# A fused block of feed-forward, recurrence and mixture of experts: another order of the recurrence, the shared tiles and the routing sends

### What does this kernel compute?

```python
def reference(x, cond, ...):                 # x: 2 x 1024 x 256
    x = x + ffn(adaln(x, cond))              # first layer, quantized weights, gelu
    # second layer: gated recurrence, then mixture of experts
    f, i = sigmoid(x @ W_f.T + b_f), sigmoid(x @ W_i.T + b_i)
    s = f + i + EPS
    info = i / s * (x @ W_h.T + b_h)
    log_cumprod = cumsum(log(f / s + EPS), axis=1)
    padded = concatenate([zeros, log_cumprod], axis=1)
    hidden = cumsum(exp(log_cumprod[:, -1:] - padded[:, :-1]) * info, axis=1)
    hidden = hidden + exp(log_cumprod) * cond[:, None, :]
    out = swiglu(hidden, shared_gate_up, shared_down)        # I = 938
    probs = softmax(hidden @ gate_weight.T)                  # 8 experts
    top_p, sel = top_k(probs, 2)
    top_p = top_p / (sum(top_p) + 1e-8)
    for e in range(8):                                       # cw: top_p by expert
        out = out + cw[..., e:e+1] * swiglu(hidden, gate_up[e], down[e])
    return x + out
```

### What does the change do?

- Recurrence: the gates of batch 0's four pieces are made first, with the shared weight units split between them; then all its logarithms, scans and exponentials. The division by the gate sum is no longer an exponential and a product: GpSimd takes the sum's logarithm off inside the exponent (`less_sum`). Batch 1's gate sums and logarithms move from tiles 0 and 1 to ahead of tile 0.
- The logits of batch 0 move from ahead of `recurrence(7)` to TensorE's place behind the products of tile 0; rows 4 to 7 move from ahead of tile 0 into tile 2. Logits of batch 1 and the choice of experts move up a tile each.
- The maxima and splits of experts 0 and 1 move from tiles 6 to 15 into tiles 10 to 16, by tables. Their maximum over the partitions is a TensorE transpose and a spreading matmul instead of GpSimd's all-reduce.
- Sends: 16 at tile 9 and 16 at tile 10, in place of 8 at each of tiles 9 to 12.
- ScalarE's and VectorE's first five routed tiles are written out, ahead of the loop.

```diff
-
-BESIDE = {6: [(0, 0), (0, 1)], 8: [(0, 2)], 10: [(0, 3)], 11: [(1, 0), (1, 1)], 12: [(0, 4)], 13: [(1, 2)],
-          14: [(1, 3)], 15: [(1, 4)]}
 FIRST_LATE = 2
 SPLIT_TO = ROUTED + E - FIRST_LATE
+
+
+MAXIMA = {10: ((0, 0, 1), (0, 0, 0), (0, 1, 1)), 11: ((0, 1, 0), (1, 0, 1), (1, 1, 1)), 12: ((1, 0, 0), (1, 1, 0))}
+OWN = {11: 0, 12: 1}
+HIGH_AT = {13: (((0, 0), (0, 1)), (), ((0, 2), (0, 3))), 14: (((0, 4),), ((0, 5),), ((0, 6), (0, 7))),
+           15: ((), ((1, 0), (1, 1)), ((1, 2), (1, 3))), 16: (((1, 4),), ((1, 5),), ((1, 6), (1, 7)))}
+LOW_AT = {13: ((), ((0, 0),), ((0, 1), (0, 2))), 14: (((0, 3),), ((0, 4),), ((0, 5), (0, 6))),
+          15: (((0, 7),), ((1, 0),), ((1, 1), (1, 2))), 16: (((1, 3),), ((1, 4),), ((1, 5), (1, 6), (1, 7)))}
 HALVES = SEQ // BLK
 
 
...
-LOGITS, CHOOSE, WEIGH, PLACE = 6, 7, 8, 9
-LOGITS_AT = ((2, 0), (6, D))
+SENDS = {9: range(0, T), 10: range(T, TOPK * T)}
+
+
+SCANS = (0, 1)
+ROWS = {2: 4, 5: 8, 7: 12}
+EXPS = 2
+TERMS = (3, 4)
+TURN = (5, 7)
+LOGITS, CHOOSE, WEIGH, PLACE = 5, 6, 8, 9
+LOGITS_AT = (6, D)
+
 
 
...
-            def times_inverse(batch, c):
+            def less_sum(batch, c):
 
                 m = batch * DC + c
                 t = slice(batch * SEQ, (batch + 1) * SEQ)
-                pool.wait_ge(scaled, HALVES * (m + 1))
-                pool.wait_ge(inv_ready, m + 1)
-                G.tensor_tensor(cand[:, c, t], cand[:, c, t], igate[:, c, t], ALU.mult).then_inc(info_ready, 1)
-
-            for batch in range(BATCH):
-                for c in range(DC):
-                    m = batch * DC + c
-                    for n in (HALVES * m + 1, HALVES * m + 2):
-                        b, _ = rec_at(n - 1)
-                        t = slice(b * BLK, (b + 1) * BLK)
-                        pool.wait_ge(gates_done, n)
-                        G.tensor_tensor(cand[:, c, t], cand[:, c, t], igate[:, c, t], ALU.mult).then_inc(scaled, 1)
-                    if batch == 0:
-                        times_inverse(batch, c)
+                pool.wait_ge(logs_run, 2 * m + 2)
+                G.tensor_tensor(fgate[:, c, t], fgate[:, c, t], gsum_whole(batch, c), ALU.subtract)\
+                    .then_inc(info_ready, 1)
+
+            def times_gate(n):
+
+                b, c = rec_at(n)
+                t = slice(b * BLK, (b + 1) * BLK)
+                pool.wait_ge(gates_done, n + 1)
+                G.tensor_tensor(cand[:, c, t], cand[:, c, t], igate[:, c, t], ALU.mult).then_inc(scaled, 1)
+
+            for n in range(DC * HALVES):
+                times_gate(n)
+            for c in range(DC):
+                less_sum(0, c)
+            for n in range(DC * HALVES, NB * DC):
+                times_gate(n)
 
...
-                if k in (2, 3):
-                    times_inverse(1, k - 2)
+                if k in SCANS:
+                    less_sum(1, SCANS.index(k))
                 if k >= 2:
                     pool.wait_ge(meta_ready, k - 1)
                     add(k - 2, (k - 2) % RING)
-                for e, step in BESIDE.get(k, ()):
-                    if step == 1:
-                        full_max(e + 1)
                 if k == PLACE:
                     pool.wait_ge(route_ready, 1)
...
-            def inverse(batch, c):
-
...
-                A(igate[:, c, t], gsum_whole(batch, c), ACT.Exp, scale=-1.0).then_inc(inv_ready, 1)
-
...
-                act.wait_ge(logs_run, 2 * m + 2)
+                act.wait_ge(info_ready, m + 1)
                 A(fgate[:, c, t], fgate[:, c, t], ACT.Exp).then_inc(exps_ready, 1)
 
...
             def drain_rows(t0):
 
                 for t in range(t0, t0 + 4):
-                    act.wait_ge(rowt_done, t0 + 4)
+                    act.wait_ge(rowt_done, t - t % 2 + 2)
...
-            for n in range(2):
-                gates(n)
-                drain_x1r(n)
-            weight_high(SHARED_SLOT, 0, (0,))
-            logs(0, 0)
+            gates(0)
+            drain_x1r(0)
+            weight_high(SHARED_SLOT, 0, (0, 1))
+            gates(1)
+            drain_x1r(1)
+            weight_high(SHARED_SLOT, 0, (2, 3))
             gates(2)
             drain_x1r(2)
-            weight_high(SHARED_SLOT, 0, (1,))
-            inverse(0, 0)
+            weight_high(SHARED_SLOT, 0, (4, 5, 6))
             gates(3)
             drain_x1r(3)
-            logs(0, 1)
+            for c in range(DC):
+                logs(0, c)
             exps(0, 0)
-            inverse(0, 1)
-            weight_high(SHARED_SLOT, 0, (2,))
+            weight_high(SHARED_SLOT, 0, (7,))
             gates(4)
             drain_x1r(4)
-            weight_high(SHARED_SLOT, 0, (3,))
             exps(0, 1)
-            weight_high(SHARED_SLOT, 0, (4, 5))
             for n in (5, 6):
                 gates(n)
                 drain_x1r(n)
-            weight_high(SHARED_SLOT, 0, (6, 7))
             drain_rows(0)
             gates(7)
             drain_x1r(7)
-            drain_rows(4)
+            for c in range(DC):
+                logs(1, c)
...
+            def high_at(k, place):
+
+                for e, n in HIGH_AT.get(k, ((), (), ()))[place]:
+                    weight_high(e, e + 1, (n,))
+
...
+                if k in ROWS:
+                    drain_rows(ROWS[k])
                 if k >= 1:
...
                     act.wait_ge(consts, 12)
                 norm_h(k)
-                for e, step in BESIDE.get(k, ()):
-                    high_step(e, step, 2)
-                if k == LOGS:
-                    for c in range(DC):
-                        logs(1, c)
-                    for c in range(DC):
-                        inverse(1, c)
+                high_at(k, 2)
                 if k == EXPS:
                     for c in range(DC):
                         exps(1, c)
...
-            for steps, splits in (((ROUTED, SPLIT_TO), True), ((SPLIT_TO, LAST), False)):
+            for u in range(RING):
+                routed(ROUTED, u, True, first=True)
+            for steps, splits in (((ROUTED + 1, SPLIT_TO), True), ((SPLIT_TO, LAST), False)):
                 with act.Fori(*steps) as q:
                     for u in range(RING):
...
             add_gates(0)
             weight_scales(0)
+            low_halves(SHARED_SLOT, 0, (0,))
             add_gates(1)
-            low_halves(SHARED_SLOT, 0, (0,))
-            run_logs(0, 0)
+            low_halves(SHARED_SLOT, 0, (1, 2, 3))
             add_gates(2)
-            run_logs_back(0, 0)
-            low_halves(SHARED_SLOT, 0, (1,))
+            low_halves(SHARED_SLOT, 0, (4, 5, 6))
             add_gates(3)
-            run_logs(0, 1)
-            run_logs_back(0, 1)
-            low_halves(SHARED_SLOT, 0, (2,))
+            for c in range(DC):
+                run_logs(0, c)
+                run_logs_back(0, c)
             sum_terms(0, 0)
-            low_halves(SHARED_SLOT, 0, (3, 4))
+            low_halves(SHARED_SLOT, 0, (7,))
             sum_terms(0, 1)
-            low_halves(SHARED_SLOT, 0, (5, 6, 7))
             dve.wait_ge(consts, 12)
-            make_rows(0)
-            keep_logits(0)
-            take_shared_meta(0)
-            make_rows(4)
-
+            V.tensor_copy(out_wgt[:, 0:T], winv[:, 1, 0:1].to_broadcast([P, T]))
+            V.tensor_copy(dst[:, 0:T], rowid[:])
+            for n in (4, 5):
+                add_gates(n)
+            make_rows(0, 2)
+            for n in (6, 7):
+                add_gates(n)
+            make_rows(2, 2)
...
             for k in range(T):
                 times_up(k, k == 0)
-                if k + 1 < T:
-                    take_shared_meta(k + 1)
-                else:
+                if k + 1 == T:
                     take_meta(T, 0, (xin_ready[0], 16), scales_of(T))
-                beside = BESIDE.get(k, ())
-                for e, step in beside:
-                    if step == 0:
-                        dve.wait_ge(ld_exp[e], 16)
-                    weight_step(e, step, 0)
-                for n in SUMS.get(k, ()):
-                    add_gates(n)
+                low_at(k, 0)
+                if k == 1:
+                    keep_logits(0)
                 if k in SCANS:
                     run_logs(1, SCANS.index(k))
                 h_scales(k)
-                if k == LOGITS:
-
-                    make_rows(T // 2)
-                    for e, step in beside:
-                        weight_step(e, step, 1)
+                low_at(k, 1)
+                if k == LOGITS + 1:
                     keep_logits(1)
-                if k == TURN[1]:
-                    make_rows(T // 2 + 4)
-                if k not in EARLY_LOW and k != LOGITS:
-                    for e, step in beside:
-                        weight_step(e, step, 1)
                 if k >= 1:
                     low_h(k - 1)
                 if k in SCANS:
                     run_logs_back(1, SCANS.index(k))
                 if k in TERMS:
                     sum_terms(1, TERMS.index(k))
-                if k in EARLY_LOW:
```

(163 more changed lines are left out.)

12 lines of the change are left out of this document (1 added, 11 removed).

### What did one profiled run look like?

The page is one execution under the profiler, slowest core; times in us unless marked ns, Lnnn a source line. Parts: engine busy times, 40 slices in busy tenths (PEclk is TensorE's granted clock), DMA queues, the critical chain, the costliest instruction groups (busy, mean ns, idle before and its releaser), DMA issues.

```text
span 702.9 us, 12620 instructions
## 1 busy us (share of the span) xinstructions
PE 619.5 (88%) x3728; PEld 386.2 (55%) x3729; DVE 469.1 (67%) x982; ACT 479.0 (68%) x690; POOL 187.9 (27%) x206
## 2 busy tenths in 40 slices
PE   5696989668958899879589999999999999999994
PEld 2342434245435476546356666666666666666663
DVE  2898986793637796786356785767768676743331
ACT  2698937992587636677456978778787886866661
POOL 2060001420015201177722232222222222222222
PEclk9898999866879889999979999999999999999998
DMA  8970013010001163122376626211211212121112
GB/s 290 371 281 0 1 61 139 30 46 16 0 1 16 14 235 121 16 83 90 93 254 193 201 32 199 36 30 30 36 31 30 30 30 37 30 30 23 17 16 22
DMA packets 25872, 56.48 MB, mean 80 GB/s; under 512 B 3024, under 2 KB 22096, under 8 KB 24432
## 3 DMA queue, kind: packets, MB, share of 16 engines
q1 hardware_dynamic: 16320, 44.47, 18.0%
q0 software_dynamic: 9520, 11.61, 10.8%
HBM read 37.18 MB, written 18.89 MB: 80 GB/s over the span
## 4 chain that ended last, share of the span: by engine, by line
PE 62%; DVE 14%; ACT 9%; issue 7%; POOL 5%; DMA 2%; POOLq 0%; SPq 0%; ACTq 0%; DVEq 0%
PE ps L1406 28%; PE ps L1429 15%; PE ps L1440 5%; POOL moved_rows L574 5%; PE ps L1324 4%; PE ps L1359 3%; PE ps L1298 2%; PE ps L1375 2%; DVE weight_slots L940 2%; DVE weight_slots L1032 1%; DVE work L1173 1%; PE ps L1397 1%; DVE weight_slots L936 1%; DVE h_T L1196 1%; DVE weight_slots L933 1%
## 5 line engine op out<-in xcount | busy, mean ns | idle before, releaser
L1406 PE MATMUL ps<-weight_slots,xT 128*128 (+1 forms) x1320 | 281.3, 370 | 15.6 <-ACT xT L736 14.3
L1406 PEld LDWEIGHTS ps<-weight_slots,xT 128*128 128x128 f16 x1320 | 130.6, 99 | 147.7 <-ACT xT L736 13.8
L549 POOL DMA_INDIRECT out_rows<-yb,idx x55 | 87.1, 1584 | 309.3 <-ACT yb L732 241.6
L1429 PE MATMUL ps<-weight_slots,h_T 128*128 (+1 forms) x1155 | 140.3, 278 | 10.6 <-DVE h_T L1199 10.6
L1429 PEld LDWEIGHTS ps<-weight_slots,h_T 128*128 128x128 f16 x1155 | 112.2, 99 | 27.2 <-DVE h_T L1199 6.2
L1173 DVE TENSOR_TENSOR work<-work,ps 128x938 f32<-128x938 f32 x55 | 62.2, 1131 | 85.2 <-PE ps L1406 60.6
L1196 DVE TENSOR_TENSOR h_T<-ps,h_T 128x896 f16<-128x896 f32 x55 | 59.9, 1089 | 52.2 <-ACT h_T L740 52.0
L727 ACT ACTIVATE work<-work 128x938 f32<-128x938 f32 x55 | 54.1, 984 | 41.9 <-DVE work L1173 41.9
L736 ACT ACTIVATE xT<-ps 128x512 f16<-128x512 f16 x55 | 32.8, 597 | 67.3 <-PE ps L1397 67.0
L676 ACT ACTIVATE weight_slots<-weight_slots,wscale (+1 forms) x72 | 64.3, 893 | 4.9 <-DVE weight_slots L959 3.9
L959 DVE SCALAR_TENSOR_TENSOR weight_slots<-weight_slots,wscale (+2 forms) x63 | 65.3, 1038 | 3.0 <-ACT weight_slots L676 0.6
(11 more groups left out here) (197 smaller groups left out, 686.1 us busy)
## 6 DMA issues: line engine op xcount, KB each, us to landing
weight_slots<-in_experts SPq DMA_DIRECT2D x9, 2900.0 KB, 10.9
moved_rows<-weight_slots SPq DMA_DIRECT2D x1, 5070.0 KB, 31.4
xin<-moved_rows SPq DMA_DIRECT2D x39, 130.0 KB, 2.1
weight_slots<-in_x_t SPq DMA_DIRECT2D x4, 512.0 KB, 6.9
out_rows<-work SPq DMA_DIRECT2D x16, 128.0 KB, 1.8
weight_slots<-in_w_in_t SPq DMA_DIRECT2D x1, 1024.0 KB, 11.3
weight_slots<-in_w_out SPq DMA_DIRECT2D x1, 1024.0 KB, 11.6
out_rows<-yb,idx POOLq DMA_INDIRECT x55, 3.8
```

The costliest lines, as they stand in the source:

```text
L549: G.indirect_dma_start(out, bass.IndirectOffsetOnAxis(ap=idx[:, u:u + 1], axis=0), yb[:, u, :], None, compute_op=ALU.add).then_inc(added, 16)
L1406: ins = M(bank(2 * which + b, 0, HALF), xT[:, part, c, :], Wh[:, bass.ds(at + (a + low * I + b * HALF), HALF)], start=(c == 0 and part == ...
L1429: M(bank(6, 0, D), h_T[:, part, c, :], Wh[:, bass.ds(at + (a + low * DU), D)], start=(c == 0 and part == 0 and low == 0), stop=False)
```

### How long did it take before?

| | |
|---|---|
| time, median of 3 runs (range) | 707.47 us (707.45 to 707.67) |
| the profiled execution: its time, its span | 704.69 us, 702.9 us |
| mean granted TensorE clock | 0.937 |
| busy share of the span | PE 88%, PEld 55%, DVE 67%, ACT 68%, POOL 27% |
| the chain that ended last | PE 62%, DVE 14%, ACT 9%, issue 7%, POOL 5%, DMA 2% |

### Faster or slower?

New time over old: 1.0064, so slower.

| | before | changed |
|---|---|---|
| time, median of 20 runs (range) | 706.55 us (704.91 to 709.61) | 711.34 us (707.72 to 714.47) |
| ratio to the kernel before | | 1.0064, 95% interval 1.0048 to 1.0080 |
| span of the profiled execution | 702.9 us | 711.8 us |

A forecast was written before the change was run, and what follows sets the result against it. Tiles were taken as bound by TensorE, except three stretches before the routed tiles; gains of 6 + 4 + 3, about 13 us, gave 695 us, 8 in 10 between 685 and 705, faster 0.85.

The forecast's parts named there:

- Routed tiles keep their pace: In the routed tiles, after the first routed rows reach TensorE: pace unchanged, so no gain or loss was counted there.
- the 13 us of the forecast: Whole kernel: the summed gain, 6 us ahead of tile 0, 4 us by tile 9 and 3 us from the sends.
- Sends in two runs are about 7 us shorter: From first send to first routed rows: two or three adds and one all-reduce leave from between sends, about 7 us.
- Ahead of tile 0, 6 us sooner: Chain ahead of tile 0: logits and rows 4 to 7 leave, batch 1's logarithms come in; about 6 us sooner.
- batch 0's rows, forecast 3 us sooner: Ahead of tile 0: later gates, earlier scans and fewer ScalarE table changes bring batch 0's rows about 3 us sooner.
- Ten us sooner by tile 9: Start of tile 9: 6 us gained ahead of tile 0 plus 4 us more by tile 9.
- the 4 us forecast between tiles 0 and 9: Tiles 0 to 9: lost logarithms, inverses, table loads and maxima outweigh logits added in tile 0; 4 us sooner.
- Three to five us lost in tiles 10 to 16: Tiles 10 to 16: maxima, TensorE's waits for them and ScalarE's weight splits cost 3 to 5 of the sends' 7 us.
- the strongest way to a slower kernel that the forecast named: Tiles 11 to 16 lengthen some 15 us beyond the sends and logits fill the first tiles: 712 us; slower 0.11.

### Why was the forecast wrong?

The forecast was 695 us against 707.47 us: 6 us ahead of tile 0, 4 us up to tile 9, 7 us from the sends less 3 to 5 us lost in tiles 10 to 16, and routed tiles at their old pace. Measured were 711.34 us beside 706.55 us of the kernel before, ratio 1.0064 (1.0048 to 1.0080).

**The main cause** is a load on GpSimd that the change moved from where nobody waited to where all engines wait. Where GpSimd goes over from element-wise products to an all-reduce, it changes its configuration, and then nothing runs on it for about 6 us (5.91 us ahead of expert 2's all-reduce); that stretch is what is called the load here. Before, this came in tile 6, with expert 0's all-reduce (10.1 us from the configuration to its start, with no engine waiting). The change took the all-reduces of experts 0 and 1 off GpSimd, so the first one became expert 2's, in tile 18, where VectorE waits for its result with tile 17's values still to be split, and TensorE behind that. VectorE's wait grew from 1.2 to 10.2 us, and TensorE stood for 7.14 us and then had a granted clock of 0.50 for some 4 us. With one all-reduce of a constant added in tile 4, and nothing else changed, the kernel took 704.24 us, 7.1 us less, ratio to the kernel before 0.9959 (0.9942 to 0.9976): faster, not slower. The trace before held the price, 6.09 us of idle time ahead of an all-reduce in the first layer, but the forecast had no term for it. The Trainium skill says of this on the page GPSIMD Engine Reference, section 2.1 Instruction dispatch, that the first call to a freshly loaded kernel pays a load of approximately 6 us that no instruction of the profile shows. This case's 5.91 us in the changed kernel, and 6.08 to 6.47 us in the runs with edits, agree; the 10.1 us before do not, for a reason that no run here shows.

**Routed tiles keep their pace: the step that failed.** The forecast ended its sum at the first routed tile. At tile 18 the changed kernel was still 2.0 us ahead of the kernel before, by the starts of the product; at tile 20 it was 8.4 us behind, and it stayed there. What the first routed tiles wait for, the scale of expert 2 that GpSimd makes in its own order, behind the output adds, stood at nothing in the sum. That one wait took whatever came before it: with the maxima of experts 0 and 1 moved so that TensorE waited less for them, tile 18 began 11.1 us sooner than in the kernel before (370.79 instead of 381.90), near the 13 us of the forecast, and tile 19 4.2 us later (394.53 instead of 390.38), because VectorE now waited 16.7 us for that scale.

**Sends in two runs are about 7 us shorter: right, and no gain.** From the first send's start to the last one's took 42.3 us (295.21 to 337.51) instead of 50.4 us (299.26 to 349.63). But GpSimd also issues the adds, and the kernel issues an add only when the one before it has landed: seven of them now stood behind the last send instead of five, and the add of tile 15 was issued at 383.24 us, no sooner than before (382.38), although the last send was over 12 us sooner. With eight sends at each of four tiles put back alone the kernel took 706.09 us, 5.3 us less, as the add of tile 15 and the all-reduce behind it then came 4.6 and 4.4 us sooner. With that and the early all-reduce together it took 702.54 us, ratio 0.9942 (0.9921 to 0.9963). The two gains do not add up (8.8 us, not 7.1 and 5.3 us), since the load and the late adds stand one behind the other ahead of the same all-reduce; either one undone takes the kernel back to the time of the kernel before, or below it. And in the kernel before, the two runs of sends alone made it slower, 709.03 us, ratio 1.0053 (1.0033 to 1.0073), there because expert 1's all-reduce stood behind them and VectorE waited 19.1 us for it. So the forecast counted as a gain what costs time in either kernel: a shorter stretch of sends is a longer wait for everything else in GpSimd's order.

**Ahead of tile 0, 6 us sooner: mis-sized.** The first copy of transposed rows came 1.7 us sooner (174.07 instead of 175.80). The logits did leave the path, and the logarithms came in, as forecast. But batch 0's rows, forecast 3 us sooner, began to be turned 2.9 us later (157.90 instead of 154.98): VectorE's scans now follow one another behind all gates of the batch, and VectorE was busy for 9.93 and 9.62 us of the two stretches of 10 us from 140 to 160 us, as it had been before (9.93 and 9.71 us), so VectorE had no idle time out of which the scans could come sooner. About 1 us of these differences is not the change's: the all-reduce of the shared weights' maximum, ahead of all that was moved, started 1.07 us later in the execution that was traced (110.16 instead of 109.09), so counted from there the first copy came 2.8 us sooner.

**Ten us sooner by tile 9: 4.1 us measured** (285.28 instead of 289.33; 5.1 us counted from that all-reduce), so of the 4 us forecast between tiles 0 and 9, 2.3 us came.

**Three to five us lost in tiles 10 to 16: mis-sized, and without effect.** Tiles 11 to 15 lost 14 us against the kernel before: TensorE waited 14.3 us for the maxima, and the products behind each wait took 6.63 and 6.65 us instead of 4.98. Of this, 12.7 us came back at tile 16, which before had waited 11 us for the routed rows. With the maxima moved so that TensorE waited 5.7 instead of 14.3 us for them the kernel took 710.1 us, ratio 1.0059 (1.0037 to 1.0081), no different; with the early all-reduce as well 704.52 us, the same as with that alone. So the strongest way to a slower kernel that the forecast named, 712 us by these waits, gave the right time for the wrong reason.

What is left over, 702.54 us with both causes undone, is 3.7 us below the kernel before, measured beside it at 706.19 us. In its trace tile 9 began 4.5 us sooner than in the trace before, tile 16 2.9 us and tile 22 1.9 us, so part of the early gain is lost on the way. Why it is not more is seen in part only: with the load moved and the maxima early, VectorE still waited 11.4 us for expert 2's scale behind the adds; the early all-reduce, the early maxima and eight sends at a tile were not tried all three together.

### What carries over to other kernels?

Ask of an instruction that a change removes what it paid for besides its own work: going over from one kind of instruction to another can carry a load, and whichever instruction then comes first behind the switch inherits it. A gap marked "issue" in front of an instruction, and a configuration instruction on its queue, are the signs; one cheap call of the same kind, behind the last instruction of the other kind and where the engine is idle, took it off the path here (6.08 us of it passed in tile 4). And before a stretch of one engine's queue is made shorter by packing it, list what else stands in that queue and who waits for it: here the adds and an all-reduce, not the sends, set the time.

### What did the runs show of the hardware that was not expected?

- The load takes 5.9 to 6.5 us ahead of an all-reduce in the changed kernel and the runs made from it, 6.09 us in the first layer of the kernel before, but 10.1 us in its tile 6, and 10.5 us there with the sends in two runs. The changed kernel has two configuration instructions ahead of each of its six all-reduces in the loop (12 in all), and only the first pair is followed by idle time. In the runs with the early all-reduce the loop's line has none of them. The copies, sends and adds between that all-reduce and the next did not bring the load back.
- An output add takes 3.7 to 5.1 us from issue to landing in most cases of the chain, but 11.8 and 9.9 us between 345 and 367 us. From 345 to 356 us the DMA engines moved 283 GB/s, from 356 to 367 us 308 GB/s, and three loads of an expert's weights, 2.9 MB each, are among the issues from 285 to 410 us; that these lengthen the adds was not tested.
- TensorE's products behind the waits of 7.92 and 6.41 us for the maxima took 6.6 us instead of 4.98: for the first 3.2 us of each the granted clock was 0.50 (the lower of the two levels, 1.2 GHz), and then 0.97 and 0.96. The mean granted clock was 0.86 from 296 to 345 us, and 0.97 in the kernel before, where TensorE does not wait for them. So a wait cost more than its own length, by about 1.7 us each time, and by 2.2 us in tile 18.
